# A rational convolution's filter, computed piecewise inside earlier stages of a nine-stage network

## The chip, the core and the metric

The kernel runs on one core of a Trainium2 chip. The metric is the time of one execution in microseconds on the device (us), as the median of several runs. TensorE (PE in the rows, its weight loads PEld), VectorE (DVE), ScalarE (ACT) and GpSimd (POOL) each work through their own instructions in program order and wait for each other by semaphores; SyncE (SP) issues most DMAs.

## What is computed

A small network on 16 x 256 tokens of 64 channels runs as nine residual stages, h = h + f(layernorm(h)): token convolution, linear attention, routed FFN, batch-normed attention, a mixture of 8 experts with 128 hidden units, sliding-window attention, a mixture of 8 experts with 64 hidden units, a rational convolution, and an FFN on half of the tokens. The change concerns the filter of the rational convolution, which depends on weights alone:

```python
# b, a: numerator and denominator, 64 x 64 channel pairs, 9 taps each
H_trunc = jnp.fft.rfft(b, n=Lx, axis=-1) / jnp.fft.rfft(a, n=Lx, axis=-1)
h_trunc = jnp.fft.irfft(H_trunc, n=Lx, axis=-1)
H = jnp.fft.rfft(h_trunc, n=2 * Lx, axis=-1)
H_tf = h0.astype(H_causal.dtype) + H_causal      # H_causal = H[0]
X = jnp.fft.rfft(x, n=2 * Lx, axis=-2)
Y = jnp.einsum('bli,ijl->blj', X, H_tf)
y = jnp.fft.irfft(Y, axis=-2)
```

## The kernel before

All activations stay in SBUF as H, in 8 chunks of 512 tokens. Each stage is a block with a list of instructions written out by hand for each engine, and all engines meet at a barrier between stages. Four chunks share the four PSUM tensors PS[0] to PS[3], each of two banks of 512 columns.

The filter is made in `rational_convolution`, in a **coefficient phase** of 8 steps (STEPS) of 512 channel pairs. In one step TensorE transforms the taps to the spectra of numerator and denominator (`coefficients`, four matmuls of 32 rows, L2094); ScalarE copies and squares the denominator; VectorE multiplies numerator by denominator (`products`) and takes the reciprocal of |a|^2 (`invert`, L1974); GpSimd adds the terms and scales by the reciprocal (L1909, L1915, L1916, L1920) into `ht`. Beside each step one chunk of tokens goes through the forward transform (`forward`, L2103), and ScalarE spreads it into `xf` with four copies of 64 x 512 (L2047). When all eight steps are done, the **response phase** turns `ht` into the response for each frequency, in 16 groups: TensorE transposes and transforms (L2122 to L2125), ScalarE moves the real parts with four activations a group (L2056, L2060), VectorE the imaginary ones. Then come 128 products, one for each pair of frequencies, and the transform back.

An expert stage is `gelu_moe`; `again` is true in the first of the two (prefix m1, 128 hidden units, 32 rounds) and false in the second (m2, 16 rounds). Its prologue turns the normalised tokens, computes the router's logits, picks two experts a token on VectorE in 18 short steps (`Gating`, L1029 to L1054), and splits the weights into three bfloat16 parts. The loop then runs, a round for one pair of chunks and one slab of experts: TensorE `gates`, `hidden` and `output`, ScalarE Gelu, VectorE the product `gw` (L1200). In rounds of the first half VectorE also prepares the second half of the tokens (`ahead`): statistics in round 0, `norm_apply` in round 2 of the first stage (four subtractions L162, four multiplications L172), which waits for the reciprocal root that GpSimd takes (`norm_rstd`, L156), and a second gating in rounds 10 to 12. `rouse` is a run of transposes whose result is not used. `gelu_moe` of the first kind begins with 24 of them, of the second with 44.

Between the two, `window_attention` sends each of 8 chunks through a chain of stages whose order on every engine follows a table of places n (`ladder`); a chunk follows the one before by 57 places. Ahead of them all, the tail of `batchnorm_attention` sums over channels (a chain of small steps between VectorE and TensorE, from L971), then centres, applies relu (ScalarE) and turns each chunk back.

## Time and profile before

| what | value |
|---|---|
| median of 3 runs | 849.91 us (846.54 to 850.06) |
| profiled execution, its own time | 854.18 us |
| span from its first to its last instruction | 852.4 us |
| mean granted TensorE clock | 0.822 |
| busy share of the span | PE 74%, DVE 61%, ACT 39%, POOL 32% |

The busy shares are means over stages with different limits, so the stages are read one by one. A granted clock of 1.00 is 2.4 GHz and of 0.50 is 1.2 GHz. Times in rows count from the start of the span; the number in brackets at the end of a row of the timeline is idle time of the engine before it and what ended it.

### The profile page before, as it was taken

To read this page: it belongs to the slowest core of one execution; us is meant where nothing else is said; L and a number is where in the kernel's file an instruction comes from. 1 tells how busy PE (TensorE), PEld (TensorE's weight loads), DVE (VectorE), ACT (ScalarE), POOL (GpSimd) and SP (SyncE) were. 2 spreads that over 40 slices of the span, in tenths; PEclk is the share of its full clock that TensorE was granted. 3 is DMA by queue.
4 is the path that set the end of the run, shared out by engine and by line. 5 is a ranking of instruction groups with operands and counts; after the bars stand their busy time and mean duration, and the time that the engine had idled before them with its cause. 6 is when DMAs were issued, how large, how long until landed. Compare 5 with 4: busy or idle time off the path is not lost. (4 is left out here: it accounts for less than half of the span.)

```text
span 852.4 us, 12948 instructions
## 1 busy us (share of the span) xinstructions
PE 630.7 (74%) x4476; PEld 418.0 (49%) x4476; DVE 519.1 (61%) x1402; ACT 331.4 (39%) x635; POOL 273.4 (32%) x233
## 2 busy tenths in 40 slices
PE   1489755774879378999759999777877652988774
PEld 1446644653767252322347878672322111984653
DVE  0105588653465747567657884428365898744797
ACT  1123201342545223544335553113432974831453
POOL 6431921414030101001157774322001698600420
PEclk9879768686999558989859996566898866999987
DMA  8652231100000010000000000040000000000011
GB/s 275 192 174 69 76 80 45 66 2 1 1 1 0 1 67 1 0 2 1 33 6 12 13 7 12 1 176 0 1 0 31 5 0 0 2 3 1 1 26 25
DMA packets 18781, 30.02 MB, mean 35 GB/s; under 512 B 6434, under 2 KB 15650, under 8 KB 18082
## 3 DMA queue, kind: packets, MB, share of 16 engines
q1 hardware_dynamic: 16162, 19.80, 7.6%
q0 software_dynamic: 2560, 9.44, 3.5%
q8 instruction: 36, 0.59, 0.3%
q14 instruction: 23, 0.19, 0.1%
HBM read 27.25 MB, written 1.05 MB: 33 GB/s over the span
## 5 line engine op out<-in xcount | busy, mean ns | idle before, releaser
L156 POOL TENSOR_TENSOR norm_rstd<-norm_var,minus_half 128x16 f32<-128x16 f32 x16 | 47.4, 2961 | 316.6 <-DVE norm_var L150 316.6
L1247 ACT ACTIVATE m_g<-PS,w_slot 128x512 f32<-128x512 f32 x96 | 60.7, 685 | 73.4 <-PE PS L1301 64.4
L1200 DVE TENSOR_TENSOR m_gw<-m_g,PS 128x512 f32<-128x512 f32 x96 | 61.3, 682 | 41.1 <-PE PS L1309 27.4
L1301 PE MATMUL PS<-m_xT,w_slot 64*128 64x512 f32 x192 | 70.2, 684 | 6.9 <-ACT m_g L1247 6.8
L1325 PE MATMUL PS<-m_gw,w_slot 128*64 128x512 f32 x192 | 57.2, 666 | 0.0
L252 PE MATMUL PS<-w_base,tok_windows 128*128 128x128 f32 x128 | 21.4, 342 | 29.1 <-DMA tok_windows<-in_emb,tok_ids 21.1
L232 POOL DMA_INDIRECT tok_windows<-in_emb,tok_ids x32 | 30.5, 953 | 22.1 <-PE PS L263 9.6
L1309 PE MATMUL PS<-m_gT,m_sel 48*128 48x512 bf16 x96 | 24.1, 418 | 17.8 <-DVE m_gw L1200 12.1
L2047 ACT COPY rat_xf<-PS 64x512 f32<-64x512 f32 x32 | 33.1, 1034 | 10.4 <-PE PS L2103 10.1
L138 DVE BATCH_NORM_STATS2 norm_halves<-H 128x6 f32<-128x64 f32 x256 | 33.8, 209 | 1.3 <-PEq L2637 1.2
L252 PEld LDWEIGHTS PS<-w_base,tok_windows 128*128 128x128 f32 x128 | 19.4, 180 | 30.7 <-issue 13.3
L2103 PE MATMUL PS<-w_slot,norm_xn 128*128 128x512 f32 x32 | 23.5, 876 | 14.0 <-DVE norm_xn L1984 14.0
L1301 PEld LDWEIGHTS PS<-m_xT,w_slot 64*128 64x128 f32 x192 | 23.9, 213 | 17.9 <-ACT m_g L1247 14.6
L1309 PEld LDWEIGHTS PS<-m_gT,m_sel 48*128 48x128 bf16 x96 | 5.5, 94 | 52.4 <-DVE m_gw L1200 33.0
L308 DVE COPY tok_windowsT<-PS 128x512 f32<-128x512 f32 x8 | 5.4, 690 | 38.5 <-remote 16.9
L1325 PEld LDWEIGHTS PS<-m_gw,w_slot 128*64 128x64 f32 x192 | 10.5, 144 | 37.1 <-DVE m_gw L1200 26.5
L172 DVE TENSOR_TENSOR norm_xn<-norm_xc,norm_rstd 128x256 f32<-128x256 f32 x56 | 22.9, 469 | 9.2 <-POOL norm_rstd L156 9.2
L1974 DVE RECIPROCAL rat_hf<-rat_hf 128x512 f32<-128x512 f32 x8 | 26.7, 3338 | 0.0
L545 POOL TENSOR_TENSOR rff_routed<-rff_routed,rff_shared 128x2048 f32<-128x2048 f32 x6 | 25.1, 4180 | 0.6 <-DVE rff_shared L371 0.6
L106 PE MATMUL PS<-w_base 128*128 128x128 f32 x104 | 16.1, 329 | 11.3 <-PEq L2637 11.3
L875 ACT ACTIVATE bna_prob<-PS,bna_top 128x256 f32<-128x256 f32 x32 | 14.7, 472 | 23.9 <-DVE bna_top L764 23.9
L1478 POOL TENSOR_TENSOR win_rms<-win_ms,win_minus_half 128x16 f32<-128x16 f32 x8 | 23.2, 2905 | 1.7 <-DVE win_ms L1546 1.7
(341 smaller groups left out, 1669.0 us busy)
## 6 DMA issues: line engine op xcount, KB each, us to landing
rff_routed<-in_routed SPq DMA_DIRECT2D x64, 129.0 KB, 2.1
rat_hf<-in_rat_taps SPq DMA_DIRECT2D x1, 2048.0 KB, 8.2
w_slot<-in_w_rat SPq DMA_DIRECT2D x1, 1589.0 KB, 12.0
w_slot<-in_w_win SPq DMA_DIRECT2D x1, 1378.5 KB, 5.8
w_slot<-in_w_m SPq DMA_DIRECT2D x1, 1329.0 KB, 5.6
w_slot<-in_w_early SPq DMA_DIRECT2D x1, 1092.0 KB
out<-H SPq DMA_DIRECT2D x8, 128.0 KB, 2.2
win_v<-win_v SPq DMA_DIRECT2D x8, 97.5 KB, 2.2
```

The costliest lines, as they stand in the source:

```text
L138: ins = nc.vector.bn_stats(N.st[:, w * G4 + g, :], x_of(w)[:, g, :])
L156: nc.gpsimd.tensor_tensor(N.rstd[:], N.var[:], C.minus_half[:], ALU.pow).then_inc(S["norm_rstd"], 1)
L232: nc.gpsimd.indirect_dma_start(win[:, (it * W + w) % slots, g, :], None, dram["emb"], bass.IndirectOffsetOnAxis(ap=ids[:, at:at + 1], axis ...
L252: ins = nc.tensor.transpose(PS[w][:, k, g * P:(g + 1) * P], win[:, slot(it, w), g, at:at + P], ident)
L545: add(w, w, bcast(self.shared[:], 1, SEGS), ALU.add).then_inc(self.added[c], 1)
L1200: nc.vector.tensor_tensor(gw[:, i % 2, half, :], g[:, i % 2, half, :], gate_bank[half], ALU.mult)\
L1247: nc.scalar.activation(g[:, i % 2, half, :], hid_bank[(n - 1) % 3], ACT.Gelu, bias=b1[:, s:s + 1])\
L1301: nc.tensor.matmul(hid_bank[n % 3], w1[lane(half), s, :], pair_of(xT, pair)[lane(half)], start=True, stop=True).then_inc(S["hid_ps"], 1)
L1309: nc.tensor.matmul(gate_bank[half], sel[lane(half, PW), s * P:(s + 1) * P], pair_of(gT, pair)[lane(half, PW)], start=True, stop=True)\
L1325: ins = nc.tensor.matmul(y[half], w2[:, s, :], gw[:, i % 2, half, :], start=False, stop=(s == SL - 1))
L1974: nc.vector.reciprocal(inv[:, s % 2], q[:, s % 2]).then_inc(S["inv"], 1)
L2047: ins = nc.scalar.copy(dst, banks[6 + c % 2][half * D:(half + 1) * D, :] .rearrange("p (t x l) -> p t x l", t=2, x=2))
```

## The change

The class `Filter` takes the place of `Coefficients`. The eight steps are done in pieces in three earlier stages: the transforms of steps 0 to 3 and their copies to SBUF in the tail of the batch-normed attention, those of steps 4 to 7 in the prologue of the first expert stage; six of the eight squares on ScalarE in rounds 2 to 7 there; products and sums of all steps (`ratio`) on GpSimd in the first expert stage; the reciprocals in 32 quarters on VectorE, one at the end of each round, in the second half of the first expert stage and in all rounds of the second; the scaling on GpSimd in the second. The 24 transposes at the head of the first expert stage are gone. In the rational convolution forward transforms and response groups now share one phase; VectorE makes three of the eight chunks' copies to `xf`, and the response groups go round three PSUM tensors instead of four. In the window attention transposes without use are added at both ends. The batch norm's tail goes round three banks instead of four.

```diff
@@ -891,10 +897,20 @@
+            def move_spectra(s):
+                for k in range(2):
+                    C.filter.move(act, s, k, [PS[2 + k][:]])
+
+            move_spectra(0)
+            move_spectra(1)
             for c in range(CHUNKS):
                 at = slice(c * T, (c + 1) * T)
                 act.wait_ge(S["centred"], c + 1)
                 nc.scalar.activation(junk[:, at], FT[:, at], ACT.Relu, bias=C["bna_beta"]).then_inc(S["y"], 1)
+            C.filter.square(act, 0)
+            move_spectra(2)
+            C.filter.square(act, 1)
+            move_spectra(3)
...
@@ -967,6 +983,13 @@
+            def spectra(s):
+                for k in range(2):
+                    C.filter.transform(pe, C, s, k, [PS[2 + k][:, c, :] for c in range(2)])
+
+            pe.wait_ge(S["FT"], CHUNKS)
+            spectra(0)
...
@@ -977,14 +1000,17 @@
+            spectra(1)
...
-                if c >= W:
-                    pe.wait_ge(S["h_new"], c - W + 1)
+                if c >= 3:
+                    pe.wait_ge(S["h_new"], c - 2)
...
@@ -1121,7 +1148,15 @@
+                    for s in range(STEPS // 2, 3 * STEPS // 4) if it else range(STEPS // 2):
+                        C.filter.scale(pool, s)
+                else:
+                    for s in range(3, STEPS) if it else range(3):
+                        C.filter.ratio(pool, s, scratch[:])
             prepare_next_rstd(nc, pool, C)
+            if not again:
+                for s in range(3 * STEPS // 4, STEPS):
+                    C.filter.scale(pool, s)
...
@@ -1201,6 +1236,10 @@
+                if not again:
+                    C.filter.invert(v, 2 * STEPS + i)
+                elif i >= n_round:
+                    C.filter.invert(v, i - n_round)
...
@@ -1235,8 +1274,16 @@
+            if again:
+                move_spectra(4)
             for k in range(2):
                 copy_x(0, k)
+            if again:
+                move_spectra(5)
...
@@ -1246,6 +1293,10 @@
+                if again and i < 2:
+                    move_spectra(6 + i)
+                elif again and 2 <= i < 8:
+                    C.filter.square(act, i)
...
@@ -1261,7 +1312,8 @@
-            rouse(nc, C, y_bank[1], 24 if again else 44)
+            if not again:
+                rouse(nc, C, y_bank[1], 44)
...
@@ -1334,16 +1386,30 @@
+            if again:
+                spectra(4)
             for k in range(2):
                 turn_x(0, k)
+            if again:
+                spectra(5)
             logits(0)
             hidden(0)
             hidden(1)
+            if again:
+                spectra(6)
+            pe.wait_ge(S["identb"], 1)
             turn_parts(0)
+            if again:
+                spectra(7)
+                for k in range(2):
+                    pe.wait_ge(C.filter.moved[k], STEPS)
...
@@ -1811,6 +1877,15 @@
+                    pe.wait_ge(S["mixed"], 2)
+                    rouse(nc, C, PS[3][:, 1, :], 16)
+                if n == 560:
+                    pe.wait_ge(S["h_new"], W + 1)
+                if n % 4 == 0:
+                    if 58 <= n < 228:
+                        rouse(nc, C, PS[3][:, 1, :], 5 if n < 115 else 3 if n < 172 else 1)
+                    if 560 <= n < 660:
+                        rouse(nc, C, PS[0][:, 1, :], 2 if n < 620 else 4)
...
@@ -1843,45 +1918,101 @@
+    def transform(self, pe, C, s, k, to):
+
+        if s == 0 and k == 0:
+            pe.wait_ge(C.sem("coef"), C.count("coef"))
+            pe.wait_ge(self.loaded, 16)
+        if s:
+            pe.wait_ge(self.moved[k], s)
+        for c in range(2):
+            rows = slice((2 * k + c) * QUAD, (2 * k + c + 1) * QUAD)
+            self.nc.tensor.matmul(to[c], C["rat_spectrum"][rows, :], self.taps[rows, s * STEP:(s + 1) * STEP],
+                                  start=True, stop=True).then_inc(self.made[k], 1)
+
+    def move(self, act, s, k, parts):
+        act.wait_ge(self.made[k], 2 * s + 2)
+        raw = self.raw[s][:, k]
+        n = 2 // len(parts)
+        for j, ps in enumerate(parts):
+            ins = self.nc.scalar.copy(raw[:, j * n:(j + 1) * n], ps)
+        ins.then_inc(self.moved[k], 1)
+
+    def square(self, act, s):
+        act.wait_ge(self.moved[1], s + 1)
+        self.nc.scalar.activation(self.of(s), self.raw[s][:, 1], ACT.Square).then_inc(self.squared, 1)
+
+    def ratio(self, pool, s, scratch):
+
+        pool.wait_ge(self.moved[0], s + 1)
+        pool.wait_ge(self.squared, s + 1)
+        of = self.of(s)
+        self.nc.gpsimd.tensor_tensor(self.inv[:, s], of[:, 0], of[:, 1], ALU.add).then_inc(self.power, 1)
+        num, den = self.raw[s][:, 0], self.raw[s][:, 1]
+        if s:
+            pool.wait_ge(self.sums, 2 * s)
+        self.nc.gpsimd.tensor_tensor(scratch, bcast(num[:, 1], 1, 2), den, ALU.mult).then_inc(self.terms, 1)
+        pool.wait_ge(self.terms, 2 * s + 1)
+        self.nc.gpsimd.tensor_tensor(den, bcast(num[:, 0], 1, 2), den, ALU.mult).then_inc(self.terms, 1)
+        pool.wait_ge(self.power, s + 1)
+        pool.wait_ge(self.terms, 2 * s + 2)
+        self.nc.gpsimd.tensor_tensor(of[:, 0], den[:, 0], scratch[:, 1], ALU.add).then_inc(self.sums, 1)
+        self.nc.gpsimd.tensor_tensor(of[:, 1], scratch[:, 0], den[:, 1], ALU.subtract).then_inc(self.sums, 1)
+
+    def invert(self, v, n):
+
+        s, k = n // 4, n % 4
+        at = self.inv[:, s, k * P:(k + 1) * P]
+        v.wait_ge(self.power, s + 1)
+        self.nc.vector.reciprocal(at, at).then_inc(self.inverted, 1)
+
+    def scale(self, pool, s):
+        pool.wait_ge(self.inverted, 4 * s + 4)
+        pool.wait_ge(self.sums, 2 * s + 2)
+        self.nc.gpsimd.tensor_tensor(self.of(s), self.of(s), bcast(self.inv[:, s], 1, 2), ALU.mult).then_inc(self.ready, 1)
...
@@ -1891,6 +2022,16 @@
+        by_dve = (1, 3, 5)
+        by_act = [c for c in range(CHUNKS) if c not in by_dve]
+        RING = W - 1
...
@@ -1939,6 +2054,29 @@
+            norm_stats(nc, v, S, lambda w: x_of(W + w), N, 1)
+            move_xf(1)
+            for c in (W, W + 1):
+                normalise(c)
+            move_xf(3)
+            for c in (W + 2, W + 3):
+                normalise(c)
...
@@ -2059,6 +2152,13 @@
+            move_xf(0)
+            move_xf(2)
+            for g in range(PAIRS // 2):
+                if g in (2, 5, 6):
+                    move_xf({2: 4, 5: 6, 6: 7}[g])
+                real_parts(g)
...
@@ -2076,58 +2176,55 @@
+            for c in range(W):
+                forward(c)
+            pe.wait_ge(C.filter.ready, STEPS)
+            for g in range(PAIRS // 2):
+                respond(g)
+                if g in (1, 3, 4, 5):
+                    forward({1: 4, 3: 5, 4: 6, 5: 7}[g])
```

GpSimd in the first expert stage (`again`), from its first instruction into the window attention. m_ marks tensors of an expert stage, rat_raw the spectra, rat_ht the filter, rat_inv |a|^2 and then its reciprocal; branches and ISA stand at the stage's end. Before:

```order
L1111 MEMSET m_parts 128x512
L156 TENSOR_TENSOR norm_rstd<-norm_var,minus_half 128x16 x2
L1075 UNCONDITIONAL_BRANCH
L2637 ISA
L1457 UNCONDITIONAL_BRANCH
L1462 MEMSET win_minus_half 128x24
```

After, from the third step (step 2) to the first row of the fourth:

```order
L1976 TENSOR_TENSOR rat_inv<-rat_ht 128x512
L1980 TENSOR_TENSOR m_scratch<-rat_raw 128x1024
L1982 TENSOR_TENSOR rat_raw<-rat_raw 128x1024
L1985 TENSOR_TENSOR rat_ht<-rat_raw,m_scratch 128x512
L1986 TENSOR_TENSOR rat_ht<-m_scratch,rat_raw 128x512
L156 TENSOR_TENSOR norm_rstd<-norm_var,minus_half 128x16
L1976 TENSOR_TENSOR rat_inv<-rat_ht 128x512
```

The five rows of one step now stand three times behind the memset and ahead of this first L156, and five times between it and the second L156.

ScalarE in the same stage, from its first instruction into the loop (the L1247, later L1294, behind the table load are Gelus, two to a round). Before:

```order
L1237 CAST m_sel<-w_slot 128x1024
L1222 ACTIVATE m_xT<-PS,w_slot 128x512 x2
L1230 ACTIVATE m_gate_e<-m_gate_m 128x16
L1247 ACT_TABLE_LOAD
L1247 ACTIVATE m_g<-PS,w_slot 128x512 x14
L1222 ACTIVATE m_xT<-PS,w_slot 128x512
```

After:

```order
L1276 CAST m_sel<-w_slot 128x1024
L1964 COPY rat_raw<-PS 128x512 x4
L1261 ACTIVATE m_xT<-PS,w_slot 128x512 x2
L1964 COPY rat_raw<-PS 128x512 x4
L1269 ACTIVATE m_gate_e<-m_gate_m 128x16
L1294 ACT_TABLE_LOAD
L1294 ACTIVATE m_g<-PS,w_slot 128x512 x2
L1964 COPY rat_raw<-PS 128x512 x4
L1294 ACTIVATE m_g<-PS,w_slot 128x512 x2
L1964 COPY rat_raw<-PS 128x512 x4
L1294 ACTIVATE m_g<-PS,w_slot 128x512 x2
L1969 ACTIVATE rat_ht<-rat_raw 128x2x512
```

The last row is the square of step 2, for which GpSimd's third step waits: it now stands behind the Gelus of round 2.

## Rows read from the trace of the kernel before

**Rows 1.** Windows by stage, the columns named in its first line

```profile
core 0: us, PE busy (x) PEld busy (x) DVE busy (x) ACT busy (x) POOL busy (x), PEclk, DMA share, GB/s
301.00:418.00 117.00, 104.51 (x440) 37.52 (x440) 70.70 (x190) 50.59 (x78) 6.32 (x3) 0.87 0.04 13
518.00:563.00 45.00, 36.02 (x268) 32.22 (x264) 17.41 (x51) 8.55 (x15) 13.45 (x25) 0.51 0.01 3
658.00:749.00 91.00, 57.52 (x299) 33.81 (x301) 78.19 (x128) 68.29 (x112) 66.20 (x35) 0.79 0.02 8
```

**Rows 2.** Timeline, ends of the coefficient phase: start, duration, what, [idle before]

```profile
657.71 0.20 POOL L1903 MEMSET rat_ends<- 128x128 f32 x1 [16.35 <-POOLq L2637]
...
723.58 0.48 PE L2122 MATMUL PS<-w_base,rat_ht 128*128 128x128 f32 x1 [9.82 <-POOL rat_ht L1920]
```

**Rows 3.** Groups by line, coefficient phase: count, busy us, mean ns, idle before

```profile
L2047 ACT COPY rat_xf<-PS 64x512 f32<-64x512 f32 x32 | 33.1, 1034 | 10.4 <-PE PS L2103 10.1
L1974 DVE RECIPROCAL rat_hf<-rat_hf 128x512 f32<-128x512 f32 x8 | 26.7, 3338 | 0.0
L2103 PE MATMUL PS<-w_slot,norm_xn 128*128 128x512 f32 x32 | 23.5, 876 | 14.0 <-DVE norm_xn L1984 14.0
L1920 POOL TENSOR_TENSOR rat_ht<-rat_hf 128x1024 f32<-128x1024 f32 x8 | 18.8, 2351 | 2.3 <-DVE rat_hf L1974 1.4
...
L1909 POOL TENSOR_TENSOR rat_hf<-rat_hf 128x512 f32<-128x512 f32 x8 | 10.5, 1311 | 9.7 <-ACT rat_hf L2042 9.6
```

**Rows 4.** Groups by line, 723.5 to 748.9 us, the response phase

```profile
L2056 ACT ACTIVATE rat_hf<-PS,w_slot 128x128 f32<-128x128 f32 x32 | 11.9, 475 | 9.9 <-PE PS L2125 9.0
L2060 ACT ACTIVATE rat_hf<-PS,rat_bias 128x128 f32<-128x128 f32 x32 | 11.7, 476 | 0.0
```

**Rows 5.** Timeline of DVE and POOL where they overlap, coefficient phase

```profile
707.50 2.34 POOL L1920 TENSOR_TENSOR rat_ht<-rat_hf 128x1024 f32<-128x1024 f32 x1
...
707.67 2.45 DVE L1984 TENSOR_TENSOR norm_xn<-norm_xc,norm_rstd 128x256 f32<-128x256 f32 x1
```

**Rows 6.** Timeline of DVE just before the first expert stage

```profile
298.74 1.43 DVE L172 TENSOR_TENSOR norm_xn<-norm_xc,norm_rstd 128x256 f32<-128x256 f32 x4 [0.75 <-POOL norm_rstd L156]
```

**Rows 7.** Timeline, prologue of the first expert stage

```profile
301.17 5.35 PE L106 MATMUL PS<-w_base 128*128 128x128 f32 x24 [7.58 <-PEq L2637]
...
312.81 0.29 DVE L1029 TENSOR_TENSOR m_gate_logit<-PS,w_slot 128x128 f32<-128x128 f32 x1 [10.00 <-PE PS L1284]
...
315.40 0.29 DVE L1040 TENSOR_TENSOR m_gate_eq<-m_gate_rest,m_gate_m 128x128 f32<-128x128 f32 x1
...
322.55 1.28 DVE L1200 TENSOR_TENSOR m_gw<-m_g,PS 128x512 f32<-128x512 f32 x2 [0.77 <-PE PS L1309]
```

**Rows 8.** Timeline, first rounds of its loop

```profile
326.01 1.26 ACT L1247 ACTIVATE m_g<-PS,w_slot 128x512 f32<-128x512 f32 x2 [5.54 <-PE PS L1301]
...
326.94 2.90 POOL L156 TENSOR_TENSOR norm_rstd<-norm_var,minus_half 128x16 f32<-128x16 f32 x1 [25.29 <-DVE norm_var L150]
...
331.66 1.42 DVE L172 TENSOR_TENSOR norm_xn<-norm_xc,norm_rstd 128x256 f32<-128x256 f32 x4
...
333.00 2.50 DVE L1200 TENSOR_TENSOR m_gw<-m_g,PS 128x512 f32<-128x512 f32 x4
```

**Rows 9.** Timeline of DVE, the second gating, and a late round, of that stage

```profile
357.41 0.29 DVE L1031 TENSOR_TENSOR m_gate_d<-m_gate_logit,m_gate_m 128x128 f32<-128x128 f32 x1
...
360.56 0.28 DVE L1040 TENSOR_TENSOR m_gate_eq<-m_gate_rest,m_gate_m 128x128 f32<-128x128 f32 x1
...
408.48 1.28 DVE L1200 TENSOR_TENSOR m_gw<-m_g,PS 128x512 f32<-128x512 f32 x2 [0.91 <-PE PS L1309]
```

**Rows 10.** Timeline of DVE, second expert stage

```profile
601.63 1.28 DVE L1200 TENSOR_TENSOR m_gw<-m_g,PS 128x512 f32<-128x512 f32 x2 [4.28 <-ACT m_g L1247]
```

**Rows 11.** Timeline of PE: batch norm's first sum; one round of transforms

```profile
281.00 0.58 PE L971 MATMUL PS<-bna_running,w_slot 64*128 64x1 f32 x2 [1.30 <-DVE bna_junk L790]
...
697.31 2.09 PE L2094 MATMUL PS<-rat_hf,w_slot 32*128 32x512 f32 x8
```

220 lines of the change are left out of this document (94 added, 126 removed).

## The prediction

> **What bounds the kernel now.** I read the windows by stage first, since no engine bounds the whole: the first expert stage is TensorE's (104.5 of 117 us busy), the stretch from 658 to 749 us is not (57.5 of 91), and there three engines share the load [rows 1]. The timeline cuts that stretch: the coefficient phase runs from 657.7 to 723.6, 65.9 us, and ends with TensorE waiting 9.8 us for GpSimd's last scaling [rows 2]. The groups show why it is long: in 65.9 us ScalarE's copies to `xf` take 33.1, VectorE's reciprocals 26.7, GpSimd's scaling 18.8, and each step passes from engine to engine [rows 3]. The response phase then runs to 748.1, 90.4 us after the stage began, and is ScalarE's: 11.9 + 11.7 = 23.6 us of activations in 24.5 [rows 4].
>
> One more thing must be read, because GpSimd gets 40 long instructions beside VectorE's work in a stage where it had three of any length [rows 1]. At 707.67 VectorE starts a product of two SBUF tensors, 128x256; GpSimd is in a 2.34 us instruction that ends at 709.84, and VectorE's ends at 710.12, after 2.45 us [rows 5]. With GpSimd idle four of the same shape take 1.43 us together, some 0.42 each [rows 6]. So VectorE sat until GpSimd's instruction was over and then did its 0.28 us of remainder.
>
> The Trainium skill, SBUF — State Buffer, section Who interferes with whom, has the rule: a VectorE instruction with two SBUF inputs, or a copy in a two-port mode, and a GpSimd instruction that reads SBUF exclude each other for a whole instruction, while a VectorE instruction with one SBUF input does not contend. It speaks against this change; by it my sum stands, and without it the second rival's.
>
> **The change, part by part.** Stage times count from that stage's start (301.1 for the first expert stage).
>
> *Rational convolution, a gain.* The coefficient phase goes, its transfers to `xf` stay. ScalarE makes five copies of 4 x 1.03 us [rows 3] = 4.15 and the same 23.6 us of activations. Forward transforms 0 and 1 take about 2.9 us each (23.5 over 8) [rows 3]; ScalarE's first copy ends near 7, its second near 14. VectorE does statistics, two copies (4 x 0.65, my estimate from the 0.594 us of its 254-column copy in the response phase, not faster), four normalisations and the Nyquist terms, to about 18; the first response group needs its bias. Then ScalarE has 23.6 + 3 x 4.15 = 36 us: the phase ends at 54 to 56, say 55, against 90.4: **-35.4**.
>
> *First expert stage, GpSimd against VectorE.* One filter step on GpSimd is three instructions of 1.31 and two of 2.35 us [rows 3]: 8.6 us. Steps 0 and 1 run from 0.5 to about 19, longer by 0.2 for each VectorE instruction that slips in. The 5.35 us of transposes go and four transforms, about 2, come, so the logits are there at 9.9 in place of 11.7 [rows 7]. But of VectorE's next eight gating steps five read two SBUF tensors and each waits out one GpSimd instruction: L1040 ends at 19.6 in place of 14.5. Behind it lie 6.9 us to the first `gw` [rows 7], and new on that path are the transforms of steps 6 and 7 and ScalarE's eight copies, since TensorE waits for all of them before `gates(0)`: 3.3 us of them show. First `gw` at 29.8, not 21.4: **+8.4**.
>
> GpSimd's third step waits for the square (1.03) behind the Gelus of round 2. These ended 4.7 us after the first `gw` began (327.27 against 322.55) [rows 7, 8], so the step starts near 29.8 + 4.7 + 1.1, about 36; the reciprocal root, which started at 25.8 [rows 8], is queued behind that step and now starts near 45 (8.6 us, and 0.2 for each of four subtractions of VectorE, which hold on to one GpSimd instruction each). It takes 2.9 to 48. Then GpSimd goes straight on with step 3, and the four multiplications wait for 1.3, 2.35, 2.35 and 1.3 us: round 3 starts at 56.1. Before it started at 31.9 [rows 8]; take off the 8.4 and **+15.9** is left. Queued behind on VectorE is every later `gw`, and so Gelu and `output`.
>
> Rounds 3 to 7 gain a square of 1.03 us on ScalarE, hidden but for **+0.8**. The second gating began 24.4 us after round 3 (357.41 against 333.00) [rows 8, 9], so it now comes near 81, GpSimd has 11 us left then (steps 3 to 7, 5 x 8.6 from 48, end near 92). Again each two-input step takes a whole GpSimd instruction: L1031 to L1040 takes 10.7 us in place of 3.4 [rows 9]: **+7.3**.
>
> In the late rounds TensorE sets 2.19 us, VectorE works 1.28 and idles 0.91 [rows 9]. A quarter reciprocal is 3.34/4 = 0.83 us and a little start-up [rows 3], so it just fits; in the six rounds with statistics and normalisation VectorE has no gap: 6 x 0.9 = **+5**. After two stalls TensorE starts at the low clock again: **+2**, my estimate.
> Stage: 8.4 + 15.9 + 0.8 + 7.3 + 5 + 2 = **+39.4**.
>
> *Second expert stage.* Here VectorE has gaps of up to 4.3 us in the first half [rows 10], which hide a reciprocal, but in seven of the 16 rounds I find it ahead of VectorE work that others wait for (the statistics of rounds 0 and 10, the weights of round 6): 7 x 0.93 = +6.5. Scaling of step 6 meets the normalisation of round 11: one 2.35 us wait; step 3's meets the first gating, 0.2. **+9**. Adding tokens and the other scalings fall into idle stretches, but if they did not, each would cost 2.35.
>
> *Batch norm's tail.* The transforms of step 0 stand ahead of the first sum, which started at 281.00; at the low clock four take 2.1 us [rows 11], of which 1.2 is late. Transforms and copies of step 1 stand ahead of the first relu, +0.7. The remaining ScalarE work (6 us) ends with VectorE's normalisation. **+1.9**.
>
> *Window attention.* The last 45 us run at a granted clock of 0.51, that is at 1.2 GHz, with TensorE 36 us busy [rows 1]. Bounds: if the added transposes (70; 5.35/24 = 0.22 us each at 1.2 GHz [rows 7], half of it at 2.4 GHz, so 8 to 15 us) never raise the clock, they cost up to +8 beyond TensorE's 9 us of gaps; if they raise it at once, 18 us of work go and some 12 come off the end. They start at place 560, near 530 us, when most of that stretch is under way, and stand in a full queue first. At the front 16 transposes now stand ahead of the first turn, +3, won back by faster first chunks. I take **-2.5**.
>
> Sum: -35.4 + 39.4 + 9 + 1.9 - 2.5 = +12.4. On the profiled execution's 854.2 that is 866.6; the median of the runs shown lies 4.3 lower, so 849.9 + 12.4 = **862.3 us**.
>
> **Rivals.**
> *(a) Forecast, 862, chance 0.62.* The filter's work costs more in the expert stages than its phase did.
> *(b) GpSimd's instructions hold up few of VectorE's: faster.* One mechanism, in the first expert stage. If they did not wait, the prologue would lose 5.1 less, the stretch around the root 7.5 less (0.8 ahead of it, and 8.1 - 1.4 behind it; its queueing stays), the second gating 7.3 less, and the second stage 2.5 less: 862.3 - 22.4 = 839.9. Against it stand the 2.45 us of [rows 5], for it that no row shows small 128x128 steps under 1.3 us instructions. The sign turns where the first expert stage loses under 27 us instead of 39.4. Chance 0.17, and 0.08 more for cases in which half of it holds, at 851.
> *(c) The added transposes work at once, at both ends.* -12 in place of -2.5: 852.8, chance 0.06.
> *(d) They only fill TensorE's queue, and response groups with forward transforms on three PSUM tensors stumble.* +8 in place of -2.5, and 3 more: 862.3 + 13.5 = 875.8, chance 0.07.
>
> **From these the numbers.** What a measurement here tells from no change is 0.5%, 4.2 us: 845.7 to 854.2. (b) is faster, its half and (c) lie in between, the rest is slower: 0.17, 0.14, 0.69. The likeliest case alone spans 854 to 870 (the clock estimates, 2 us, and the root's wait, 6). The range leaves out the lower half of (b) and the upper of (d): 842 to 874.
>
> **What would show it.** The first expert stage should last about 156 us instead of 117, with VectorE's two-input steps of gating at 1.3 to 2.6 us and root L156 starting about 45 us into it. The second should last about 9 more. From the rational convolution's start to the first product: 55 instead of 91 us, with ScalarE busy all through. Clock in the window attention's last 30 us: up to 1.00 at the very end. I am wrong if gating steps stay at 0.29 us beside GpSimd's instructions, or if L156 isn't late.

## The result, and the profile after

The changed kernel takes 860.62 us (median of 4 runs, 858.94 to 861.64) against 849.98 of the kernel before (846.54 to 850.58, on the same chip): a ratio of 1.0132, 95% interval 1.0099 to 1.0164. The forecast was 862.3 us, and "slower" with a chance of 0.69. Its profiled execution took 859.94 us, with a span of 858.1 against 852.4.

First the page of the changed kernel, then its windows by stage (first expert stage, the last 19 us of the window attention, second expert stage, rational convolution up to its first product; the columns are those of [rows 1]):

```profile
span 858.1 us, 13352 instructions
PE 636.6 (74%) x4664; PEld 424.3 (49%) x4664; DVE 547.6 (64%) x1422; ACT 326.2 (38%) x639; POOL 308.7 (36%) x249
```

```profile
299.15:449.87 150.72, 107.09 (x448) 34.63 (x448) 114.42 (x206) 64.25 (x100) 74.56 (x44) 0.83 0.03 10
575.00:594.00 19.00, 16.22 (x180) 14.95 (x179) 10.09 (x39) 4.37 (x7) 7.67 (x11) 0.98 0.00 1
593.62:697.94 104.32, 77.81 (x300) 29.17 (x300) 72.82 (x174) 29.50 (x46) 31.19 (x19) 0.75 0.04 16
697.94:752.70 54.76, 41.10 (x224) 30.59 (x225) 39.58 (x116) 39.63 (x84) 16.89 (x4) 0.91 0.04 14
```

Where [rows 1] had 104.5 us of TensorE in 117, the first expert stage now has 107.1 in 150.7: its work grew by 2.6 us and the time in which it waits by 31. Stage by stage, in the two profiled executions (us):

| stage | before | after | difference | forecast |
|---|---|---|---|---|
| up to batch norm's attention | 204.7 | 201.3 | -3.5 | 0 |
| batch norm's attention | 96.4 | 97.9 | +1.5 | +1.9 |
| first expert stage | 117.3 | 150.7 | +33.4 | +39.4 |
| window attention | 145.0 | 143.8 | -1.2 | -2.5 |
| second expert stage | 94.4 | 104.3 | +10.0 | +9 |
| rational convolution to its first product | 90.8 | 54.8 | -36.1 | -35.4 |
| from there to the end | 103.9 | 105.4 | +1.5 | 0 |

The first row lies ahead of every edit and is scatter of one execution (the profiled one of the kernel before is 4.2 us over its median). The last is too: its operations are the same, and 52 us into it the changed kernel is even 0.4 us ahead.

The gain is as forecast. Groups by line of the changed kernel's 697.9 to 752.7 us:

```profile
L2033 ACT COPY rat_xf<-PS 64x512 f32<-64x512 f32 x20 | 20.9, 1044 | 8.4 <-PE PS L2196 8.2
L2033 DVE COPY rat_xf<-PS 64x512 f32<-64x512 f32 x12 | 12.5, 1038 | 3.7 <-PE PS L2196 3.5
L2149 ACT ACTIVATE rat_hf<-PS,w_slot 128x128 f32<-128x128 f32 x32 | 11.9, 477 | 1.5 <-PE PS L2212 1.0
L2153 ACT ACTIVATE rat_hf<-PS,rat_bias 128x128 f32<-128x128 f32 x32 | 11.7, 476 | 7.3 <-DVE rat_bias L2105 7.3
```

```profile
718.44 0.73 ACT L2153 ACTIVATE rat_hf<-PS,rat_bias 128x128 f32<-128x128 f32 x2 [5.72 <-DVE rat_bias L2105]
```

Against [rows 3] the reciprocals and GpSimd's products are gone, and ScalarE has 20 of its 32 copies left. VectorE's copies cost 1.04 us each, not the 0.65 that I estimated. ScalarE, of which I had forecast that it is busy all through, is busy 39.6 of the 54.8 us: the row of the timeline shows it waiting 5.72 us for VectorE's first `rat_bias`, which comes 20.3 us into the stage and not at 18. Behind that the phase took 34.3 us where I had 36, so two errors of some 2 us nearly cancel.

The loss is VectorE's. Timeline of VectorE from the head of the first expert stage and in the first gating of the changed kernel (start us, duration, engine, line):

```profile
301.01 2.30 DVE L1178 CAST m_b2b<-m_b2r 128x64 bf16<-128x64 f32 x1
...
308.68 1.04 DVE L1057 TENSOR_TENSOR m_gate_d<-m_gate_logit,m_gate_m 128x128 f32<-128x128 f32 x1
309.75 2.31 DVE L1058 SCALAR_TENSOR_TENSOR m_gate_eq<-m_gate_d,w_gate 128x128 f32<-128x128 f32 x1
312.10 0.29 DVE L1059 TENSOR_REDUCE m_gate_m<-m_gate_eq 128x16 f32<-128x128 f32 x1
312.42 2.06 DVE L1060 TENSOR_TENSOR m_gate_first<-m_gate_eq,m_gate_m 128x128 f32<-128x128 f32 x1
```

In the kernel before all the gating steps take 0.29 us, as L1029 and L1040 in [rows 7] do. The reduction between them, with one input, still does. The first row is a conversion to bfloat16 with only one input: it takes 0.22 us in e2_write_only below and 2.30 here, so some one-input instructions are held too. Next, VectorE and then GpSimd around the reciprocal root:

```profile
336.30 7.52 DVE L162 TENSOR_TENSOR norm_xc<-H,norm_mean 128x256 f32<-128x256 f32 x4
346.68 7.84 DVE L172 TENSOR_TENSOR norm_xn<-norm_xc,norm_rstd 128x256 f32<-128x256 f32 x4 [2.87 <-POOL norm_rstd L156]
354.45 1.27 DVE L1235 TENSOR_TENSOR m_gw<-m_g,PS 128x512 f32<-128x512 f32 x2
```

```profile
334.58 1.27 POOL L1976 TENSOR_TENSOR rat_inv<-rat_ht 128x512 f32<-128x512 f32 x1 [17.57 <-ACT rat_ht L1969]
...
343.50 3.08 POOL L156 TENSOR_TENSOR norm_rstd<-norm_var,minus_half 128x16 f32<-128x16 f32 x1
```

The four multiplications took 1.42 us in [rows 8] and take 7.84 here; the root starts 44.4 us into the stage (forecast 45), and round 3's `gw` comes at 55.3 (forecast 56.1). In the second gating the same again:

```profile
382.94 0.29 DVE L1059 TENSOR_REDUCE m_gate_m<-m_gate_eq 128x16 f32<-128x128 f32 x1
383.26 1.99 DVE L1060 TENSOR_TENSOR m_gate_first<-m_gate_eq,m_gate_m 128x128 f32<-128x128 f32 x1
385.28 2.38 DVE L1061 SCALAR_TENSOR_TENSOR m_gate_rest<-m_gate_first,m_gate_d 128x128 f32<-128x128 f32 x1
```

### The profile page after: what moved, and what is told of

Same layout as the page of the kernel before. It is cut to its first block and busy times, and to the rows that moved or that the text cites. A ratio compares the mean times of both kernels' runs of the same rounds, so it can differ in the third digit from the quotient of the medians.

```text
span 858.1 us, 13352 instructions
## 1 busy us (share of the span) xinstructions
PE 636.6 (74%) x4664; PEld 424.3 (49%) x4664; DVE 547.6 (64%) x1422; ACT 326.2 (38%) x639; POOL 308.7 (36%) x249
## 5 line engine op out<-in xcount | busy, mean ns | idle before, releaser
L156 POOL TENSOR_TENSOR norm_rstd<-norm_var,minus_half 128x16 f32<-128x16 f32 x16 | 47.2, 2947 | 246.4 <-DVE norm_var L150 246.4
L1294 ACT ACTIVATE m_g<-PS,w_slot 128x512 f32<-128x512 f32 x96 | 60.9, 685 | 94.1 <-PE PS L1353 94.0
L1353 PE MATMUL PS<-m_xT,w_slot 64*128 64x512 f32 x192 | 74.7, 729 | 16.5 <-ACT m_g L1294 16.3
L1361 PE MATMUL PS<-m_gT,m_sel 48*128 48x512 bf16 x96 | 27.8, 451 | 42.7 <-DVE m_gw L1235 36.5
L106 PE MATMUL PS<-w_base 128*128 128x128 f32 x292 | 40.6, 290 | 4.0 <-PEq L2738 3.3
L172 DVE TENSOR_TENSOR norm_xn<-norm_xc,norm_rstd 128x256 f32<-128x256 f32 x56 | 32.5, 640 | 11.0 <-POOL norm_rstd L156 11.0
L1353 PEld LDWEIGHTS PS<-m_xT,w_slot 64*128 64x128 f32 x192 | 25.9, 230 | 26.2 <-ACT m_g L1294 23.4
L106 PEld LDWEIGHTS PS<-w_base 128*128 128x128 f32 x292 | 34.8, 149 | 7.0 <-issue 5.2
L1998 POOL TENSOR_TENSOR rat_ht<-rat_ht,rat_inv 128x1024 f32<-128x1024 f32 x8 | 18.9, 2383 | 43.2 <-DVE rat_inv L1993 43.2
L1377 PEld LDWEIGHTS PS<-m_gw,w_slot 128*64 128x64 f32 x192 | 10.6, 146 | 40.6 <-DVE m_gw L1235 23.4
L1993 DVE RECIPROCAL rat_inv<-rat_inv 128x128 f32<-128x128 f32 x32 | 30.2, 944 | 0.0
L308 DVE COPY tok_windowsT<-PS 128x512 f32<-128x512 f32 x8 | 5.4, 690 | 38.4 <-remote 21.4
L162 DVE TENSOR_TENSOR norm_xc<-H,norm_mean 128x256 f32<-128x256 f32 x56 | 29.3, 582 | 0.0
L494 PE MATMUL PS<-w_slot,lin_aT 128*128 128x128 f32 x32 | 7.9, 389 | 24.4 <-DVE lin_aT L401 24.4
L545 POOL TENSOR_TENSOR rff_routed<-rff_routed,rff_shared 128x2048 f32<-128x2048 f32 x6 | 25.1, 4177 | 0.6 <-DVE rff_shared L371 0.6
```

Of the source, the lines that this page charges most:

```text
L106: nc.tensor.transpose(bank[:, 0:P], C["ident"], C["ident"])
L156: nc.gpsimd.tensor_tensor(N.rstd[:], N.var[:], C.minus_half[:], ALU.pow).then_inc(S["norm_rstd"], 1)
L172: nc.vector.tensor_tensor(xn[:, w], xc[:, w], bcast(N.rstd[:, w * G4:(w + 1) * G4], 2, D), ALU.mult)\
L1294: nc.scalar.activation(g[:, i % 2, half, :], hid_bank[(n - 1) % 3], ACT.Gelu, bias=b1[:, s:s + 1])\
L1353: nc.tensor.matmul(hid_bank[n % 3], w1[lane(half), s, :], pair_of(xT, pair)[lane(half)], start=True, stop=True).then_inc(S["hid_ps"], 1)
L1361: nc.tensor.matmul(gate_bank[half], sel[lane(half, PW), s * P:(s + 1) * P], pair_of(gT, pair)[lane(half, PW)], start=True, stop=True)\
```

## The experiments

Theory A: the first expert stage is longer because VectorE's instructions with two SBUF inputs wait out GpSimd's, and because the root is queued behind a filter step. Theory B: it is longer because ScalarE, TensorE and VectorE have more to do in it. Of theory A's two causes I call the first the exclusion and the second the queueing. The kernels ran in three groups; each ratio is against runs of the kernel before on the same chip. Those runs were 848.5 to 851.0 us in the first group, and 841.8 to 851.0 in the other two, where some fell near 842 and most near 847 to 850, and one at 1398.9; that one is left out, and the ratios carry the scatter of the others in their intervals. Times of stages are those of one profiled execution of each kernel, and such a time scatters too: the first `gw` came 24.0 us into the first expert stage in e5_between, e6_behind, e7_end_only and e10_early_both, and 27.1 in e8_none and e9_early, with the same instructions; in the latter two the granted clock was 0.50 over the first 10 us in place of 0.83.

To compare stages I use landmarks of VectorE, in us from the stage's start: the first `gw` (end of the prologue), the stretch from it to round 3's `gw` (the root's), rounds 3 to 10, the stretch over the second gating (round 10 to 11), and the rest.

| kernel | first `gw` | root's stretch | rounds 3-10 | second gating | rest | stage |
|---|---|---|---|---|---|---|
| before | 21.4 | 10.5 | 19.7 | 6.7 | 59.1 | 117.3 |
| after | 29.6 | 25.7 | 22.0 | 11.6 | 61.8 | 150.7 |
| e1_root_first | 30.9 | 23.0 | 22.5 | 12.3 | 61.9 | 150.6 |
| e2_write_only | 24.0 | 20.9 | 22.0 | 6.7 | 61.2 | 134.8 |
| e5_between | 24.0 | 11.2 | 19.7 | 8.1 | 62.7 | 125.6 |

**e1_root_first.** In the first expert stage the root goes ahead of filter step 2.

```diff
-                    for s in range(3, STEPS) if it else range(3):
+                    for s in range(2, STEPS) if it else range(2):
```

> Edit: in the first expert stage GpSimd does ratio steps 0 and 1 before the reciprocal root and step 2 behind it, in place of steps 0 to 2 before it; nothing else is moved and no work is added or taken away. Theory A (the queue and the exclusion): the root stood 9.3 us behind a step that waits for its square, so it starts at about 35.5 us into the stage instead of 44.4, round 3's first gw comes at about 46.5 instead of 55.3, the stage lasts about 142 us instead of 150.7, and the whole about 852 us instead of 860.6. Theory B (the amount of work: the stage is longer because ScalarE, TensorE and VectorE do more in it): the order of two pieces on GpSimd changes nothing, the stage stays at 150 us and the whole at 860.

Measured: 861.68 us (three runs at 861.13 to 863.41, one at 851.02), ratio 1.0102 (1.0044 to 1.016); stage 150.6 in the profiled execution, which is one of the three. My number was wrong, though not for the reason that theory B gives. VectorE, then GpSimd, in this kernel:

```profile
338.74 6.93 DVE L162 TENSOR_TENSOR norm_xc<-H,norm_mean 128x256 f32<-128x256 f32 x4
345.60 7.84 DVE L172 TENSOR_TENSOR norm_xn<-norm_xc,norm_rstd 128x256 f32<-128x256 f32 x4
353.36 1.27 DVE L1235 TENSOR_TENSOR m_gw<-m_g,PS 128x512 f32<-128x512 f32 x2
```

```profile
334.80 2.91 POOL L156 TENSOR_TENSOR norm_rstd<-norm_var,minus_half 128x16 f32<-128x16 f32 x1 [17.43 <-DVE norm_var L150]
```

The root was early, as meant: it ended at 337.7, before VectorE even came to the subtractions. But seven of these eight instructions still gave way to a filter instruction each, 14.8 us in all. In the changed kernel four of them wait beside the step that also holds the root up. So the two stalls are not a sum: without the queueing, the root's stretch still took 23.0 us of the 25.7 that it took with both.

**e2_write_only.** The filter's steps on GpSimd only write, and read nothing (the filter's products are left out).

```diff
+        def fill(out, sem, times):
+            for _ in range(times - 1):
+                self.nc.gpsimd.memset(out, 1.0).then_inc(self.filled, 1)
+                self.fills += 1
+                pool.wait_ge(self.filled, self.fills)
+            self.nc.gpsimd.memset(out, 1.0).then_inc(sem, 1)
...
-        self.nc.gpsimd.tensor_tensor(scratch, bcast(num[:, 1], 1, 2), den, ALU.mult).then_inc(self.terms, 1)
+        fill(scratch[:, 0], self.terms, 5)
```

> Edit: in all eight ratio steps GpSimd's tensor-tensor instructions are replaced by runs of memsets that write 128x512 and read nothing: three of them, some 1.4 us, for a 1.3 us instruction, five, some 2.35 us, for a 2.35 us one; waits, places and everybody else's work stay (the filter's products are left out, so the convolution's result is another). Theory A (a VectorE instruction with two SBUF inputs waits out a GpSimd instruction that reads SBUF): the gating steps of the first expert stage return to 0.3 us beside GpSimd's work. The prologue loses 5 us less, the four multiplications and the four subtractions around the root together take 3 us instead of 15.4, the second gating 3.4 instead of 9.1: the stage lasts about 128 to 132 us instead of 150.7, with the root still late, and the whole about 838 to 842. The scaling steps of the second expert stage are as they were, it stays at 104. Theory B (the amount of work, or any long instruction on GpSimd, reading or not): the gating steps keep 1.3 to 2.4 us, the stage 145 us or more, the whole 855 or more.

Measured: 842.17 us (841.16 to 843.19, 4 runs), ratio 0.9908 (0.9892 to 0.9924). VectorE in the first gating and around the root, then GpSimd:

```profile
309.71 0.29 DVE L1057 TENSOR_TENSOR m_gate_d<-m_gate_logit,m_gate_m 128x128 f32<-128x128 f32 x1
310.04 0.29 DVE L1058 SCALAR_TENSOR_TENSOR m_gate_eq<-m_gate_d,w_gate 128x128 f32<-128x128 f32 x1
...
332.69 1.43 DVE L162 TENSOR_TENSOR norm_xc<-H,norm_mean 128x256 f32<-128x256 f32 x4
343.78 1.43 DVE L172 TENSOR_TENSOR norm_xn<-norm_xc,norm_rstd 128x256 f32<-128x256 f32 x4 [9.66 <-POOL norm_rstd L156]
```

```profile
339.12 1.11 POOL L1981 MEMSET rat_ht<- 128x512 f32 x2
340.29 0.53 POOL L1984 MEMSET rat_ht<- 128x512 f32 x1
340.78 2.90 POOL L156 TENSOR_TENSOR norm_rstd<-norm_var,minus_half 128x16 f32<-128x16 f32 x1
```

GpSimd is busy for longer than in the changed kernel (84.9 us in the stage against 74.6), and every one of VectorE's steps is back at its old duration. The memsets are shorter, 0.53 us each, but length is not the cause. The changed kernel has two memsets of 6.92 us in its rational convolution, and beside them eight of VectorE's two-input instructions took 0.42 to 0.43 us each. GpSimd, then VectorE, beside the first:

```profile
704.03 6.92 POOL L2046 MEMSET rat_xf<- 64x8192 f32 x1
...
707.67 0.43 DVE L2062 TENSOR_TENSOR norm_xc<-H,norm_mean 128x256 f32<-128x256 f32 x1
708.13 0.42 DVE L2066 TENSOR_TENSOR norm_xn<-norm_xc,norm_rstd 128x256 f32<-128x256 f32 x1
```

A product or sum differs from a memset in that it reads (and computes); its writing and its length are out. The Trainium skill, SBUF — State Buffer, section Who interferes with whom, says the same: a VectorE instruction with two SBUF inputs contends with a GpSimd instruction that reads SBUF, not with one that only writes. The trace agrees, 0.29 us against up to 2.38; but a reading GpSimd instruction that did not hold VectorE stands in the last section. What is left is the queued root: it starts 40.6 us into the stage, and VectorE waits 9.66 us for it. The stage is 134.8 us, above my 128 to 132, since I had given the root's stretch too little, and the whole of 842.17 lies at the upper end of my 838 to 842.

**e5_between.** The same eight steps, placed by waits between VectorE's two-input stretches.

```diff
+                if again and not it:
+                    ratios([0])
+                    pool.wait_ge(S["parts"], 5)
+                    ratios([1])
...
-                    for s in range(3, STEPS) if it else range(3):
-                        C.filter.ratio(pool, s, scratch[:])
+                elif it:
+                    pool.wait_ge(S["normed"], 2 * W)
+                    ratios([2, 3, 4])
+                    pool.wait_ge(S["parts"], 10)
+                    ratios([5, 6])
             prepare_next_rstd(nc, pool, C)
+            if again:
+                pool.wait_ge(C.next_norm.S["normed"], W)
+                ratios([7])
```

> Edit: the same eight ratio steps on GpSimd in the first expert stage, placed between VectorE's two-input stretches: step 0 at the start, step 1 after the parts of the first gating, the root, steps 2 to 4 after the second normalisation, 5 and 6 after the parts of the second gating, the next stage's root, step 7 after the next stage's normalisation. No work is added or taken away. Theory A: the first gating costs 1 to 3 us in place of 5 or more, the root starts in its turn near 27 to 30 us into the stage and the multiplications behind it take 1.5 us, the second gating 3.4 instead of 9.1; what is left is the prologue's transforms and copies, the squares and the reciprocals. The stage lasts about 127 us instead of 150.7 and the whole about 837 to 841, faster than the kernel before by 1.0 to 1.5%. Theory B (the amount of work decides): the stage stays within 4 us of 150.7, the whole at 856 or more.

Measured: 834.84 us (829.47 to 835.3, 7 runs), ratio 0.9821 (0.9806 to 0.9836), the stage 125.6: both faster than I expected. The profiled execution is the fastest of the seven. VectorE at the same place:

```profile
329.80 1.43 DVE L162 TENSOR_TENSOR norm_xc<-H,norm_mean 128x256 f32<-128x256 f32 x4
331.14 1.43 DVE L172 TENSOR_TENSOR norm_xn<-norm_xc,norm_rstd 128x256 f32<-128x256 f32 x4
332.48 2.50 DVE L1248 TENSOR_TENSOR m_gw<-m_g,PS 128x512 f32<-128x512 f32 x4
```

GpSimd does the same 74 us of work in the stage, ScalarE the same 64. Theory B expected 856 or more, and it is out: of the 33.4 us by which the stage had grown, 25.1 were the order on one queue. The table also settles my estimate for the clock: rounds 3 to 10 take 22.0 us in the changed kernel and in e2_write_only, where TensorE had waited long (granted clock 0.50 in the 10 us in which it starts again in the changed kernel), and 19.7 in e5_between, where it had not (0.97): +2.3. The squares are in all three, so they cost nothing.

**e4_short_reciprocals.** Each reciprocal over 2 columns of 128, so most of the filter's inverses are left out.

```diff
-        self.nc.vector.reciprocal(at, at).then_inc(self.inverted, 1)
+        self.nc.vector.reciprocal(at[:, 0:2], at[:, 0:2]).then_inc(self.inverted, 1)
```

> Edit: the changed kernel with each of its 32 reciprocals over 2 columns in place of 128 (126 of 128 inverses are left out, so the filter is another); their places and everybody's waits stay. Theory A (the reciprocals stand at places of VectorE for which TensorE waits, ahead of the gates' expansion and of the statistics): they hold most of the second expert stage's 10 us, it lasts 96 to 98 us instead of 104.3, the 2 us left being the scaling under the normalisation; the first expert stage loses 2 to 4 of its 150.7 us; the whole lands at 849 to 852 us. Theory B (the 10 us are GpSimd's scalings, or TensorE at its lower clock for another reason): the second expert stage stays above 101 us and the whole above 857.

Measured: 846.17 us (843.53 to 849.94, 10 runs), ratio 0.9998 (0.9964 to 1.0033), under the 849 to 852 that I expected. The second expert stage takes 98.4 us (104.3 in the changed kernel), the first 146.9 (150.7). So the reciprocals cost 5.9 and 3.8 us, 9.7 together. Why they cost so much in the second stage a row of VectorE, then of TensorE, of the changed kernel shows:

```profile
657.01 0.94 DVE L1993 RECIPROCAL rat_inv<-rat_inv 128x128 f32<-128x128 f32 x1
657.88 1.35 DVE L1188 TENSOR_TENSOR m_gT<-PS,w_gate 128x256 bf16<-128x256 f32 x4
```

```profile
659.28 0.61 PE L1361 MATMUL PS<-m_gT,m_sel 48*128 48x512 bf16 x2 [2.93 <-DVE m_gT L1188]
659.68 1.91 PE L1353 MATMUL PS<-m_xT,w_slot 64*128 64x512 f32 x4
```

TensorE waits for `m_gT`, and the reciprocal stands ahead of it: 0.94 us. In the kernel before the same wait was 2.12 us and the four products behind it took 1.02; here it is 2.93, and they take 1.91, at the lower clock. In e4_short_reciprocals the wait is 2.18. The clock does not go by this wait alone: it was 2.93 us or more in ten of the profiles, in eight the four products were slow from the first, and in e2_write_only and e6_behind the clock fell only among them; in e11_only_transposes the wait was 2.12, they took 1.02, and the four products behind them took 1.97 in place of 1.08.

**e6_behind.** On top of e5_between the reciprocal of a round stands behind the round's other work, and the scaling of step 6 waits for the next stage's normalisation.

```diff
-                if not again:
-                    C.filter.invert(v, 2 * STEPS + i)
-                elif i >= n_round:
-                    C.filter.invert(v, i - n_round)
...
                 elif i == n_round + plan.apply + SL // 2:
                     prepare_next(nc, v, H, C, False, True)
+                if not again:
+                    C.filter.invert(v, 2 * STEPS + i)
+                elif i >= n_round:
+                    C.filter.invert(v, i - n_round)
...
+                pool.wait_ge(C.next_norm.S["normed"], W)
                 for s in range(3 * STEPS // 4, STEPS):
```

> Edit: on top of e5_between, VectorE's reciprocal of a round stands behind the round's other work (statistics, normalisation, gating, expansion, the preparation of the next stage) instead of ahead of it, and in the second expert stage GpSimd's scaling of step 6 waits until the next stage's normalisation is written. Theory A: TensorE no longer waits for a reciprocal where it waits for the gates or the statistics, and the normalisation loses its 2.2 us: the second expert stage lasts 96 to 99 us instead of 102.9, the first 123 to 125 instead of 125.6, and the whole 827 to 832 against 834.8. Theory B (VectorE is full, so it does not matter ahead of what a reciprocal stands): both stages within 1 us of e5_between, the whole 833 to 836.

Measured: 823.85 us (823.1 to 829.61, 6 runs), ratio 0.975 (0.9703 to 0.9797), again under what I expected. The median is 11.0 us under e5_between's, on another chip; the two profiled executions are 5.2 apart, and only that can be placed. The second expert stage falls to 98.2 us, from 102.9; the first stays at 125.6, so there the place ahead of which a reciprocal stands does not matter. VectorE at the second stage's last normalisation, first in e5_between, then in this kernel:

```profile
643.73 0.95 DVE L2006 RECIPROCAL rat_inv<-rat_inv 128x128 f32<-128x128 f32 x1
644.59 1.36 DVE L162 TENSOR_TENSOR norm_xc<-H,norm_mean 128x256 f32<-128x256 f32 x4
645.87 3.57 DVE L172 TENSOR_TENSOR norm_xn<-norm_xc,norm_rstd 128x256 f32<-128x256 f32 x4
```

```profile
645.74 1.42 DVE L172 TENSOR_TENSOR norm_xn<-norm_xc,norm_rstd 128x256 f32<-128x256 f32 x4
647.08 0.94 DVE L2007 RECIPROCAL rat_inv<-rat_inv 128x128 f32<-128x128 f32 x1
```

The 2.15 us of the scaling are gone, and with them a wait of TensorE of 3.38 us. Another 0.7 us lies between the `gw` of round 6 and that of round 8, around `m_gT` (13.5 us in e5_between, 12.7 here). But TensorE's wait for `m_gT` is still 2.93 us: the reciprocal of the round before now stands ahead of the `gw` that stands ahead of `m_gT`. The largest part left, 2.0 us, lies between the `gw` of round 12 and that of round 14 (7.1 us in e5_between, 5.1 here), where TensorE ran at the lower clock for longer in e5_between. It is not shown to come from the edit: the kernel before takes 6.4 us there and e11_only_transposes 4.8, with the same instructions. In three profiles with the old places (e5_between, e7_end_only, e8_none) the stage takes 102.9 to 105.1 us, in two with the new ones (this kernel and e9_early) 98.2 and 100.1, so the gain of the two moves is between 2.8 and 6.9 us.

**e9_early, e10_early_both.** The 16 reciprocals of the first expert stage move to its rounds 5 to 15; in the second kernel also those of the second stage, two a round, to rounds 0 to 7.

```diff
-                elif i >= n_round:
-                    C.filter.invert(v, i - n_round)
+                elif 5 <= i < 11:
+                    for k in range(2):
+                        C.filter.invert(v, 2 * (i - 5) + k)
+                elif 12 <= i < 16:
+                    C.filter.invert(v, i)
```

```diff
-                    C.filter.invert(v, 2 * STEPS + i)
+                    for k in range(2 if i < 8 else 0):
+                        C.filter.invert(v, 2 * STEPS + 2 * i + k)
```

> Edit: on top of e6_behind, the 16 reciprocals of the first expert stage stand in its rounds 5 to 10 (two a round) and 12 to 15 (one a round) in place of rounds 16 to 31. Theory A: in rounds 5 to 15 VectorE is busy 4.2 to 4.4 us in 10 and hides them; in the late rounds, where it is busy 8.4 to 9.9, they cost what e4_short_reciprocals gave back there, 3.8 us. The first expert stage lasts 121.5 to 123 us in place of 125.6, the second stays at 98, the whole lands near 820 to 821.5 against 823.9. Theory B (the late rounds are longer because of GpSimd's step 7 or TensorE's clock): no change there, and the early rounds get longer: the whole 824 or more.

> Edit: on top of e9_early, the 16 reciprocals of the second expert stage stand two a round in its rounds 0 to 7 in place of one a round in all 16. Theory A: the second half of that stage, where each of eight reciprocals shows, gives 3 to 4 us back and the first half takes 1 to 3: the stage lasts 95.5 to 98 us in place of 98.2, and the whole is 0 to 2.5 us below e9_early. Theory B: the first half has no room, since rounds 2 to 7 hold the statistics and both gatings: 4 us or more are added there, and the whole is above e9_early.

Measured: 824.92 us (819.19 to 831.03, 6 runs), ratio 0.9761 (0.9707 to 0.9815), and 828.26 us (822.02 to 829.98, 6 runs), ratio 0.9763 (0.9716 to 0.981). Neither can be told from e6_behind's 0.975. The stages: 125.5 and 123.4 us for the first; behind its first `gw` it takes 98.4 and 99.4 where e6_behind takes 101.6, so 2.2 to 3.2 us are won there, but in e9_early the first `gw` came 3 us later than in the other two, at the lower clock. My 820 to 821.5 for e9_early was too low. The second stage took 100.1 us in e9_early, where nothing in it differs from e6_behind's 98.2, and 100.7 in e10_early_both: no gain from the earlier place. For the whole, this is inconclusive.

**e3_no_transposes, e11_only_transposes.** The changed kernel without the transposes at the ends of the window attention (L1879 to L1888 in it); and the kernel before with them alone.

```diff
-                    pe.wait_ge(S["mixed"], 2)
-                    rouse(nc, C, PS[3][:, 1, :], 16)
-                if n == 560:
-                    pe.wait_ge(S["h_new"], W + 1)
-                if n % 4 == 0:
-                    if 58 <= n < 228:
-                        rouse(nc, C, PS[3][:, 1, :], 5 if n < 115 else 3 if n < 172 else 1)
-                    if 560 <= n < 660:
-                        rouse(nc, C, PS[0][:, 1, :], 2 if n < 620 else 4)
```

> Edit: the changed kernel without the transposes that were added at both ends of the window attention, all else as it is. By my prediction's term they give 2.5 us back: the window attention lasts about 146 us instead of 143.8 and the whole 863 instead of 860.6. Rival 1: they are filler in TensorE's queue and cost time; without them the stage lasts 136 to 142 us and the whole 853 to 859. Rival 2: they do nothing, and the 1.2 us by which the stage is shorter than before are scatter: the whole within 1 us of 860.6.

> Edit: the kernel before with nothing changed but the added transposes at both ends of the window attention. Theory A (they are worth what TensorE's clock gives there, and it depends on the run where the clock comes back without them): the window attention lasts 140 to 144 us in place of 145 to 151, the whole 840 to 846 against 848 to 850 of the kernel before, and its runs lie closer together. Rival (they are filler): 849 or more.

Measured: without them 864.03 us (860.64 to 864.48, 5 runs), ratio 1.0159 (1.0139 to 1.0178), window attention 145.4 us; alone 842.17 us (838.39 to 843.2, 12 runs), ratio 0.9947 (0.9923 to 0.9971), window attention 140.7. They are a small gain of their own, 0.5%. In the changed kernel the difference, 1.0159 against 1.0132, lies within the intervals. Over all profiles the stage lasts 135.6 to 143.8 us in the nine with both ends and 145.0, 145.4 and 151.2 in the three without any.

**e7_end_only, e8_none.** On top of e5_between, the front transposes left out; then all of them.

```diff
-                    pe.wait_ge(S["mixed"], 2)
-                    rouse(nc, C, PS[3][:, 1, :], 16)
...
-                    if 58 <= n < 228:
-                        rouse(nc, C, PS[3][:, 1, :], 5 if n < 115 else 3 if n < 172 else 1)
```

> Edit: on top of e5_between, the transposes at the front of the window attention are left out and those at its end stay. In the profile of e5_between TensorE's clock is 1.00 from 12 us into the stage, without them it is 0.50 to 0.60 for 36 us, and yet the first pair of chunks is written 0.7 to 2 us later with them. Theory A: the front ones cost 1 to 2 us and give nothing back, since VectorE sets the pace there: the whole 833 to 834 against 834.8, and the window attention about 138.5 to 139. Theory B: the clock that they raise is worth something in the first chunks: the whole 836 or more.

> Edit: on top of e5_between, no added transposes at either end of the window attention. Theory A: those at the end bring the clock back for the last two chunks and are worth 3 to 6 us: the window attention lasts about 145 us in place of 140 to 144, and the whole is at 838 to 840, against 834.8 with both and 833 to 834 with the end's alone. Theory B (the transposes are scatter): the whole within 1 us of e5_between.

Measured: 837.65 us (836.61 to 840.85, 8 runs), ratio 0.9904 (0.9868 to 0.9941), and 843.57 us (838.16 to 849.13, 12 runs), ratio 0.9966 (0.9929 to 1.0003), against 0.9821 with both ends. The windows of the stage's front and end, first of e5_between, then e7_end_only, then e8_none:

```profile
422.91:458.91 36.00, 31.96 (x261) 27.76 (x263) 20.99 (x56) 12.58 (x21) 17.50 (x14) 0.91 0.09 28
...
526.70:562.91 36.21, 32.27 (x313) 29.11 (x311) 16.29 (x50) 8.55 (x15) 11.55 (x20) 0.82 0.02 4
```

```profile
423.13:459.13 36.00, 24.69 (x135) 18.38 (x136) 20.95 (x57) 12.57 (x21) 20.05 (x14) 0.51 0.08 27
...
530.90:567.01 36.11, 31.92 (x313) 28.92 (x311) 16.53 (x50) 8.55 (x15) 11.54 (x20) 0.83 0.02 4
```

```profile
535.40:578.76 43.36, 33.99 (x243) 30.31 (x241) 16.51 (x50) 8.55 (x15) 11.52 (x21) 0.50 0.01 3
```

With the front ones the clock is 0.91 over the first 36 us in place of 0.51, and the first chunk is written 51.1 us into the stage in place of 55.0; with those at the end it is 0.82 in place of 0.50, and from the write of the fifth chunk to that of the seventh are 29.5 us in place of 33.8. The stage takes 140.0, 143.9 and 151.2 us. These 11.2 us are too much for the typical run, since the profiled execution of e5_between is its fastest (829.47) and that of e8_none one of its slowest (847.96); the medians, on different chips, are 8.7 us apart. The intervals of e7_end_only and e8_none just overlap, and half of e8_none's runs (838.16 to 841.52) are nearly as fast as e7_end_only's slower ones. So my expectation that the front ones cost something fails here, and e8_none is slower than the 838 to 840 that I gave it. But the gain is not constant: in the kernel before and in e3_no_transposes, without any, the clock came back some 12 us sooner than in these two, and the first chunk was written at 48.9 and 49.6, sooner than with the transposes; and in the changed kernel, with both ends, the fifth and the seventh chunk lie 33.6 us apart.

## Why the prediction was right

**Direction and size.** Every term but one is within 1.5 us. In the two profiles the edited stages together give +7.6 us; the medians differ by 10.6, for +12.4. The mechanism on which it rested, VectorE's two-input instructions waiting out GpSimd's products and sums, is shown by e2_write_only, and rival (b) is refuted by it. That the whole came within 2 us is in part luck: the first expert stage alone was 6 us over.

**First expert stage, +33.4 for +39.4.** The prologue gave +8.2 (8.4): 5.6 of it is the exclusion (gone in e2_write_only), 2.6 the transforms and copies. The 5.1 that rival (b) took for this exclusion was worked out wrongly, since it leaves out that the logits come 1.8 us sooner: with that my own numbers give 6.9, and 838.1 for rival (b) in place of 839.9. The root's stretch gave +15.2 (15.9). The second gating gave +4.9 (7.3): the first of its five steps began near the end of a GpSimd instruction and took 0.46 us, and the last followed a `gw` that was ready, beside which most of the next one went by (1.08 us). Rounds 3 to 10 gave +2.3, for 0.8 of squares and 2 of clock, and it is all clock, as e5_between shows. The rest gave +2.8 for 5: this term was mis-sized, since e4_short_reciprocals has the reciprocals at 3.8 us and the stage's rest then 0.9 us shorter than before the change.

**The root's stretch, right in sum and wrong in parts.** For rival (b) I split it into 7.5 us of exclusion and a rest of queueing. e1_root_first and e2_write_only measure each cause alone, against the 10.5 us of the kernel before: exclusion alone +12.5, queueing alone +10.5, of which 1.9 are the memsets' longer step (10.8 us for 8.9), and both together +15.2. They overlap, and a gain from removing one can't be read off such a split.

**Second expert stage, +10.0 for +9.** Reciprocals 5.9 (6.5). The four multiplications under the scaling took 3.57 us, in the changed kernel as in e5_between, in place of 1.42, for a wait of 2.35 in my sum. Most of the other 1.9 us is no cost of the change: from the `gw` of round 8 to that of round 10 are 5.1 us in the kernel before, 6.8 in e4_short_reciprocals and 6.7 in e11_only_transposes, whose instructions there are those of the kernel before.

**Window attention, -1.2 for -2.5,** within the bounds, but a number with little worth for the next kernel: in the profiles of e8_none and e5_between the stage takes 151.2 us without the same transposes and 140.0 with them. I had also priced only the first 16 of the 142 transposes at the front; the other 126 stood in my text as "won back", without a term.

**Rational convolution and batch norm, -36.1 for -35.4 and +1.5 for +1.9.** The sums are as costed. In the rational convolution VectorE's work ended 2.3 us later than I had it, since its copies took 1.04 us for 0.65, and ScalarE waited for it; what followed was 1.7 us shorter than my sum.

**Rivals.** (c) and (d), on the transposes, did not occur in the changed kernel. (b) did not occur, but e5_between goes below its 839.9, not because the exclusion is absent but because the order avoids it.

## What to carry to other kernels

Work that is moved to an idle GpSimd and reads SBUF was free in this kernel only where VectorE had no instruction with two SBUF inputs (and no conversion like L1178): lay GpSimd's steps between such stretches by waits on VectorE's own semaphores, and keep what another engine waits for ahead of them in its queue. When two stalls lie over one stretch, try both undone before judging either. Put a filler instruction behind, not ahead of, the one for which TensorE waits: in the second expert stage that and one moved scaling were worth 4.7 us in one pair of profiles, and 2.8 to 6.9 over five.
